# Self-attention: key tiles of six units added on GpSimd, k widened on ScalarE, two products of a batch moved

### Which function is being tuned?

```python
h1 = _ln(x, ln1_g, ln1_b)
x = _attn(h1, h1, a1_wq, a1_wk, a1_wv, a1_wo, a1_bo, d_q1, d_k1, d_v1, d_w1) + x
...
sim = jnp.einsum('bhid,bhjd->bhij', _fq(q, dq, 128.0, 8), _fq(k, dk, 128.0, 8)) * SCALE   # 16 heads of 16
attn = jax.nn.softmax(sim, axis=-1)
out = jnp.einsum('bhij,bhjd->bhid', _fq(attn, dw, 0.0, 8), _fq(v, dv, 128.0, 8))
out = out.transpose(0, 2, 1, 3).reshape(b, n, D)
return out @ wo + bo
```

### What does the change do?

GpSimd adds the two key tiles of `e` of units 0 to 5 into `folded`, and the sums of the first three pairs run on `folded` with half as many matmuls; the fourth pair runs on `e` as before. The widening of k to 16 bits moves from GpSimd to ScalarE. On TensorE the sums of the first three pairs come one or more places later (the third at the end of the turn) and the fourth product with v behind the k projection. VectorE's products 6 and 7 move from the end of a turn to behind the next turn's reciprocal. High and low parts of o and one half of v's widening also change places.

```diff
--- before.py
+++ after.py
@@ -254,6 +254,7 @@
 
     UNITS, HU = H // 2, 2
     PAIRS = UNITS // 2
+    FOLDED = 6
 
     XRING = 4
     ROWS = N * TT
@@ -301,6 +302,7 @@
         k16 = sc.sb("k16", [P, 2, 2, KT, N], F16)
         v16 = sc.sb("v16", [P, 4, TT, H // 2, 2, 32], F16)
         e = sc.sb("e", [P, 2, UNITS, HU, TT, N])
+        folded = sc.sb("folded", [P, FOLDED, HU, N])
         recip = sc.sb("recip", [P, QH])
         piece_a, piece_b = (sc.sb(n, [P, QH], BF16) for n in ("piece_a", "piece_b"))
         rest_a = sc.sb("rest_a", [P, QH])
...
@@ -405,12 +407,16 @@
                 def sums(t, j, pair):
                     if pair == 0:
                         hold(pe, s["recip_out"], t)
-                    pe.wait_ge(s["exp_out"], UNITS * t + 2 * pair + 2)
-                    for tt in range(TT):
+                    if 2 * pair < FOLDED:
+                        pe.wait_ge(s["fold_out"], FOLDED * t + 2 * pair + 2)
+                    else:
+                        pe.wait_ge(s["exp_out"], UNITS * t + 2 * pair + 2)
+                    for tt in range(1 if 2 * pair < FOLDED else TT):
                         for half in range(2):
                             for c in range(4):
-                                ins = nc.tensor.matmul(sums_ps[32 * c:32 * c + 32, 0:QH], sum_sel[:, pair, half, :],
-                                                       e[:, j % 2, 2 * pair + c // 2, c % 2, tt, half * QH:(half + 1) * QH],
+                                cols = slice(half * QH, (half + 1) * QH)
+                                moving = folded[:, 2 * pair + c // 2, c % 2, cols] if 2 * pair < FOLDED else e[:, j % 2, 2 * pair + c // 2, c % 2, tt, cols]
+                                ins = nc.tensor.matmul(sums_ps[32 * c:32 * c + 32, 0:QH], sum_sel[:, pair, half, :], moving,
                                                        start=pair == 0 and tt == 0 and half == 0,
                                                        stop=pair == PAIRS - 1 and tt == TT - 1 and half == 1)
                     ins.then_inc(s["sums_done"], 1)
@@ -502,17 +508,16 @@
                         scores(t, j, 1)
                     if prep:
                         project_q(t + 1, j + 1)
+                    if cur:
+                        scores(t, j, 2)
+                    if prep:
+                        project_k(t + 1, j + 1)
                     if done:
                         weigh(t - 2, j - 2, 3)
-                    if cur:
-                        scores(t, j, 2)
-                    if prep:
-                        project_k(t + 1, j + 1)
                     if quant:
                         spread(t - 1, j - 1, 0)
                         spread(t - 1, j - 1, 1)
                     if cur:
-                        sums(t, j, 0)
                         scores(t, j, 3)
                     if quant:
                         spread(t - 1, j - 1, 2)
@@ -523,7 +528,7 @@
                     if quant:
                         spread(t - 1, j - 1, 3)
                     if cur:
-                        sums(t, j, 1)
+                        sums(t, j, 0)
                         scores(t, j, 5)
                     if quant:
                         spread(t - 1, j - 1, 4)
@@ -534,7 +539,7 @@
                     if quant:
                         spread(t - 1, j - 1, 5)
                     if cur:
-                        sums(t, j, 2)
+                        sums(t, j, 1)
                     if quant:
                         weigh(t - 1, j - 1, 0)
                         spread(t - 1, j - 1, 6)
@@ -546,6 +551,8 @@
                         turn_z(t + 2, j + 2)
                     if quant:
                         weigh(t - 1, j - 1, 1)
+                    if cur:
+                        sums(t, j, 2)
                 run(pe, emit)
 
             @block.scalar
@@ -585,6 +592,12 @@
                         nc.scalar.activation(k8[:, m], k_ps[:, m], ACT.Identity, bias=k_share[:, m:m + 1],
                                              scale=k_mul[:, 0:1]).then_inc(s["k8_out"], 1)
 
+                def widen_k(t, j, h):
+                    if h == 0:
+                        act.wait_ge(s["k8_out"], KT * (t + 1))
+                        hold(act, s["scores_done"], UNITS * (t - 1))
+                    nc.scalar.activation(k16[:, j % 2, h], k8[:], ACT.Copy, scale=parity[:, h:h + 1]).then_inc(s["k16_out"], 1)
+
                 def widen_v(t, j, h):
                     if h == 0:
                         act.wait_ge(s["v8_out"], t + 1)
@@ -598,15 +611,16 @@
                         high_z(t + 1, j + 1)
                     if cur:
                         exp(t, j, 0)
+                        widen_v(t, j, 1)
                         exp(t, j, 1)
+                    if cur:
+                        exp(t, j, 2)
+                    if prep:
+                        round_q(t + 1, j + 1)
+                    if cur:
+                        exp(t, j, 3)
                     if done:
                         high_o(t - 2, j - 2)
-                    if cur:
-                        exp(t, j, 2)
-                    if prep:
-                        round_q(t + 1, j + 1)
-                    if cur:
-                        exp(t, j, 3)
                     if prep:
                         round_k(t + 1, j + 1)
                     if cur:
@@ -615,13 +629,15 @@
                         widen_q(t + 1, j + 1)
                     if cur:
                         exp(t, j, 5)
+                    if prep:
+                        widen_k(t + 1, j + 1, 0)
+                    if cur:
                         exp(t, j, 6)
                     if prep:
                         widen_v(t + 1, j + 1, 0)
+                        widen_k(t + 1, j + 1, 1)
                     if cur:
                         exp(t, j, 7)
-                    if prep:
-                        widen_v(t + 1, j + 1, 1)
                 run(act, emit)
 
             @block.vector
@@ -691,15 +707,17 @@
                         low_z(t + 1, j + 1)
                     if quant:
                         reciprocals(t - 1, j - 1)
+                    if done:
+                        quantise(t - 2, j - 2, 6)
+                        quantise(t - 2, j - 2, 7)
                     if turned:
                         moments_of(t + 2, j + 2)
                     if quant:
                         quantise(t - 1, j - 1, 0)
                         quantise(t - 1, j - 1, 1)
+                        quantise(t - 1, j - 1, 2)
                     if done:
                         low_o(t - 2, j - 2)
-                    if quant:
-                        quantise(t - 1, j - 1, 2)
                     if prep:
                         round_v(t + 1, j + 1)
                     if quant:
@@ -711,9 +729,6 @@
                         quantise(t - 1, j - 1, 5)
                     if turned:
                         normalise(t + 2, j + 2)
-                    if quant:
-                        quantise(t - 1, j - 1, 6)
-                        quantise(t - 1, j - 1, 7)
                 run(dve, emit)
 
             @block.gpsimd
@@ -732,12 +747,10 @@
                     hold(pool, s["spread_done"], UNITS * (t - 1))
                     nc.gpsimd.tensor_tensor(r_split[:, j % 2], rest_a[:], piece_b[:], ALU.add).then_inc(s["r_split_out"], 1)
 
-                def widen_k(t, j):
-                    pool.wait_ge(s["k8_out"], KT * (t + 1))
-                    hold(pool, s["scores_done"], UNITS * (t - 1))
-                    nc.gpsimd.nop(nofuse=True)
-                    for h in range(2):
-                        nc.gpsimd.tensor_scalar(k16[:, j % 2, h], k8[:], parity[:, h:h + 1], None, ALU.mult).then_inc(s["k16_out"], 1)
+                def fold(t, j, u):
+                    pool.wait_ge(s["exp_out"], UNITS * t + u + 1)
+                    hold(pool, s["sums_done"], PAIRS * (t - 1) + u // 2 + 1)
+                    nc.gpsimd.tensor_tensor(folded[:, u], e[:, j % 2, u, :, 0], e[:, j % 2, u, :, 1], ALU.add).then_inc(s["fold_out"], 1)
 
                 def flat_v(t, j):
                     pool.wait_ge(s["v8_out"], t + 1)
@@ -746,16 +759,21 @@
                     nc.gpsimd.tensor_copy(v_flat[:, j % 4], v8[:]).then_inc(s["v_flat_out"], 1)
 
                 def emit(t, j):
-                    turned, prep, quant = real(t + 2), real(t + 1), real(t - 1)
+                    turned, prep, cur, quant = real(t + 2), real(t + 1), real(t), real(t - 1)
                     if quant:
                         split_reciprocals(t - 1, j - 1)
                     if turned:
                         pool.wait_ge(s["var_out"], t + 3)
                         hold(pool, s["z_out"], t + 2)
                         nc.gpsimd.tensor_tensor(rstd[:], var_eps[:], half_power[:], ALU.pow).then_inc(s["rstd_out"], 1)
+                    if cur:
+                        for u in range(4):
+                            fold(t, j, u)
                     if prep:
```

(15 more changed lines are left out.)

### What did one profiled run look like?

How to read it: one execution, slowest core, us unless ns; L and a number is a source line. 1 busy time by engine, 2 the same in 40 slices (tenths; PEclk the granted TensorE clock), 3 DMA queues, 4 the chain that set the end, 5 groups by cost and what they waited for, 6 DMA issues and landing times. The chain is left out here.

```text
span 3661.8 us, 92213 instructions
## 1 busy us (share of the span) xinstructions
PE 3318.4 (91%) x35980; PEld 2308.7 (63%) x35980; DVE 2514.1 (69%) x4960; ACT 1970.7 (54%) x3545; POOL 1231.0 (34%) x1430
## 2 busy tenths in 40 slices
PE   5999999999998499999995799999999999937998
PEld 3666666666665377777774466666666666634665
DVE  4888888888887488788884466666666666534343
ACT  3777777777775366666661244444444444413333
POOL 3444444444442355555552122222222222130000
PEclk9999999999999799999997799999999999965555
DMA  1001100111010211111111101010101010002332
GB/s 46 31 31 34 34 31 31 34 34 31 31 34 19 58 55 56 60 55 55 56 57 55 43 28 41 27 41 28 41 27 41 28 41 24 20 12 79 100 101 90
DMA packets 95836, 159.01 MB, mean 43 GB/s; under 512 B 18519, under 2 KB 33452, under 8 KB 95020
## 3 DMA queue, kind: packets, MB, share of 16 engines
q1 hardware_dynamic: 95404, 153.12, 13.0%
HBM read 85.97 MB, written 67.11 MB: 42 GB/s over the span
## 5 line engine op out<-in xcount | busy, mean ns | idle before, releaser
L557 ACT ACTIVATE a_e<-a_scores_ps,a_score_mul 128x1024 f32<-128x1024 f32 x512 | 570.1, 1113 | 273.0 <-PE a_scores_ps L401 269.2
L661 DVE TENSOR_TENSOR a_p<-a_e,a_spread_ps 128x1024 uint8<-128x1024 f32 x512 | 605.7, 1214 | 140.6 <-PE a_spread_ps L424 140.6
L1574 ACT ACTIVATE ff_gate<-ff_g_ps,ff_bias_g 128x512 f32<-128x512 f32 x256 | 175.9, 687 | 553.5 <-PE ff_g_ps L242 553.1
L1620 DVE SCALAR_TENSOR_TENSOR ff_u<-ff_a_ps,ff_bias_a,ff_gate 128x512 f32<-128x512 f32 x256 | 191.8, 749 | 358.8 <-PE ff_a_ps L242 291.4
L1079 ACT ACTIVATE a_e<-a_scores_ps,a_score_mul 128x512 f32<-128x512 f32 x320 | 212.1, 683 | 152.7 <-PE a_scores_ps L991 151.9
L242 PE MATMUL ff_out_ps<-ff_w_hi,ff_u_hi 128*128 128x256 f16 x1024 | 279.1, 273 | 0.9 <-DVE ff_x L1639 0.9
L412 PE MATMUL a_sums_ps<-a_e,a_sum_sel 128*32 128x128 f32 x8192 | 279.3, 277 | 0.6 <-ACT a_e L557 0.6
L242 PE MATMUL ff_out_ps<-ff_w_hi,ff_u_lo 128*128 128x256 f16 x1024 | 279.1, 273 | 0.0
L242 PE MATMUL ff_out_ps<-ff_w_lo,ff_u_hi 128*128 128x256 f16 x1024 | 279.1, 273 | 0.0
L1193 DVE TENSOR_TENSOR a_p<-a_e,a_spread_ps 128x512 uint8<-128x512 f32 x320 | 208.9, 688 | 101.9 <-PE a_spread_ps L1013 101.9
L412 PEld LDWEIGHTS a_sums_ps<-a_e,a_sum_sel 128*32 128x32 f32 x8192 | 209.8, 110 | 34.8 <-issue 14.2
(11 more groups left out here) (326 smaller groups left out, 8655.6 us busy)
## 6 DMA issues: line engine op xcount, KB each, us to landing
a_xs<-x_dram SPq DMA_DIRECT2D x64, 256.0 KB, 2.6
x<-a_y SPq DMA_DIRECT2D x64, 256.0 KB, 2.0
a_x_ring<-x SPq DMA_DIRECT2D x64, 256.0 KB, 2.7
x<-a_x_ring SPq DMA_DIRECT2D x64, 256.0 KB, 2.7
ff_x<-x SPq DMA_DIRECT2D x32, 512.0 KB, 4.3
zw<-ff_z_wide SPq DMA_DIRECT2D x32, 512.0 KB, 5.0
l1c_z_ring<-zw SPq DMA_DIRECT2D x64, 256.0 KB, 3.0
out_dram<-l1c_y SPq DMA_DIRECT2D x64, 256.0 KB, 2.0
```

The costliest lines, as they stand in the source:

```text
L557: nc.scalar.activation(e[:, j % 2, u], scores_ps, ACT.Exp, scale=score_mul[:, 0:1]).then_inc(s["exp_out"], 1)
L661: nc.vector.tensor_tensor(p_bytes[u], e[:, j % 2, u], spread_ps[u % 2][:].unsqueeze(2).to_broadcast([P, HU, TT, N]), ALU.mult).then_inc(s[ ...
L1574: nc.scalar.activation(gate[:, f % 2], g_ps[f % 2][:], ACT.Gelu, bias=bias_g[:, f:f + 1], scale=1.0 / (SZ * SW)).then_inc(s["gate_out"], 1)
L1620: nc.vector.scalar_tensor_tensor(out=u[:, f % 2], in0=a_ps[f % 2][:], scalar=bias_a[:, f:f + 1], in1=gate[:, f % 2], op0=ALU.add, op1=ALU. ...
```

### How long did it take before?

| what | value |
|---|---|
| time, median of 3 runs | 3660.17 us (3659.93 to 3664.05) |
| the profiled execution's own time | 3663.64 us |
| its span | 3661.8 us |
| TensorE (PE) busy, whole span | 3318.4 us (91%) |
| VectorE (DVE) busy | 2514.1 us (69%) |
| ScalarE (ACT) busy | 1970.7 us (54%) |
| GpSimd (POOL) busy | 1231.0 us (34%) |
| in 600 to 1100 us (self-attention): PE, DVE, ACT, POOL busy of 500 us | 492.24, 438.03, 366.09, 220.06 |
| granted TensorE clock there | 1.00 of full speed |

### What was predicted before the run?

It took one chain per batch as the bound, TensorE's 7.10 us and VectorE's 10.33 us in turn (17.43 us). 0.42 - 0.2 = +0.2 us in about 62 turns, 14 us, gave 3674 us, range 3630 to 3706.

### What happened to the run time?

About level: a run takes 0.33% more time than it did.

| what | before | after |
|---|---|---|
| median of 7 runs, us | 3660.94 (3659.77 to 3664.05) | 3673.21 (3671.45 to 3674.67) |
| ratio | 1 | 1.0033, 95% interval 1.0022 to 1.0044 |
| span of the profiled execution, us | 3661.8 | 3672.8 |
| start of the first normalise of the steady turns / of the last one, us | 103.34 / 1131.70 | 100.34 / 1146.33 |
| one turn in between (59 of them), us | 17.43 | 17.73 |

The kernel became slower by 12.3 us. Filling the pipeline took 3.0 us less, 59 turns took 0.30 us more each, 17.6 us together, and behind the last normalise some 3 us came back: the loads that open the cross-attention stage are 11.7 us later (1214.32 against 1202.66). TensorE had 43 us less work per 500 us and the stage still got longer.

The account below looks back on a forecast made before the run.

Parts of the forecast that it names:

- a third thing: VectorE's products 6 and 7, moved late: said to fill its 2.1 us of waiting and never to have been on the chain.
- The first term: Third sums group, moved behind the transposes at the turn's end: adds 16 passes, 0.42 us, to TensorE's 7.10 us stretch.
- the second: Normalise on VectorE: with xb pushed later, 0.2 us of the 0.6 us between 1.62 and 1.02 us comes back, an estimate.
- The saved matmuls: 16 passes off each of three sums groups on TensorE, 1.25 us per batch; beside VectorE's stretch TensorE would only wait longer.
- a stretch in which VectorE works without a pause: From the first quantising product (809.32) to the end of normalise (819.65): 10.33 us, said to stay so.
- TensorE's stretch: From the end of normalise (802.22) to the first quantising product (809.32): 7.10 us in which TensorE leads and VectorE waits.
- GpSimd's additions fit beside the chain: Six additions on GpSimd of xb's size, 1.27 us each, without widening k: said to fit beside the chain.

### Why the prediction came true in time, and which of its steps failed

The forecast was 3674 us and the time 3673.21. The forecast was the sum of two terms, +0.42 us and -0.2 us per turn (a turn is one batch of the self-attention loop), and one claim that a third thing cost nothing. The first term is shown, the second had the right size for a wrong reason, and the claim was wrong.

That the time came out within 1 us is in part luck. The forecast had 0.2 us per turn over 62 turns, 14 us. Measured were 0.30 us over 59 turns, 17.6 us, of which some 6 us came back outside these turns, 3.0 us while the pipeline filled and some 3 us behind the last normalise, and neither was forecast.

**The saved matmuls buy nothing in the order of the kernel before: right.** The forecast said that two of the three lightened groups of sums stand beside a stretch in which VectorE works without a pause, so that TensorE only waits longer. With the sums of three pairs halved in the kernel before, 48 matmuls fewer per turn and everything else as it was, the kernel took 3659.68 us, 0.9995 of before (0.9986 to 1.0004); the wait of TensorE's weight load for z rose from 12.6 to 30.5 us per 500 us. This does not say what they are worth in another order.

**The third group, moved to the end of the turn, adds 0.42 us to TensorE's stretch: right.** It measured 0.44 us (transposes to last sums 1.68 us instead of 1.24), and the reciprocal waited 0.81 us for the last sums. With this group alone put ahead of the transposes, where TensorE waited for z, the time was 3646.85 us instead of 3673.21.

**The two late products are off the chain: wrong.** The forecast read VectorE's 2.1 us wait as room and said that filling it was free. With the products (and the fourth product with v) put back the kernel took 3644.90 us: the move had cost 28 us. The road is indirect. Between the reciprocal and the first product also stand the moments of the next batch, which end in `var_eps`; from it GpSimd makes rstd, which normalise needs. Behind two products `var_eps` ends at 818.03. GpSimd, which takes its steps in order, stood 0.9 us per turn on average ahead of rstd for it (25.1 us in 28 turns), and everything behind it came later: six additions, v's copy, and xb, the sum of x and the output bias. With rstd merely put behind four of the additions the time fell to 3651.05 us, with the products left where the change put them. The other 0.10 us per turn (17.34 against 17.25 us) is, by the traces, the product with v that stands directly ahead of the spreads; it was not moved alone.

**GpSimd's additions fit beside the chain, and normalise gets 0.2 us back: the size was right, the reason wrong.** Normalise fell from 1.62 to 1.38 us, 0.24. The forecast took 1.02 us as normalise's length without a neighbour, from an early batch; there it had v's copy on GpSimd beside it:

```profile
65.78 0.65 POOL L746 CAST a_v_flat<-a_v 128x512 f16<-128x512 int8 x1 [9.47 <-DVE a_v L677]
```

With nothing on GpSimd it took 0.73 us, in an early batch of the kernel that is the one before with only k's widening moved to ScalarE. In the traces normalise ends a fixed time behind the end of xb on GpSimd:

| kernel | xb ends | normalise starts | normalise ends | normalise's end behind xb's |
|---|---|---|---|---|
| before | 819.17 | 818.03 | 819.65 | 0.48 |
| the change | 828.03 | 827.13 | 828.51 | 0.48 |
| the change, late products put back | 808.01 | 807.48 | 808.47 | 0.46 |
| the change, rstd behind four additions | 812.97 | 812.46 | 813.44 | 0.47 |
| before, only k widened on ScalarE | 810.77 | 810.38 | 811.24 | 0.47 |

In each of these kernels this holds for all 60 turns of the steady part, within 0.46 to 0.49 us. Normalise is two instructions, and in the kernel before the first of them alone, in the turn of the table, is recorded with 1.29 us and ends 0.15 us behind xb:

```profile
818.03 1.29 DVE L649 TENSOR_SCALAR a_z<-a_xs,a_mean_var,a_rstd 128x256 f32<-128x256 f32 x1
```

So until xb ends VectorE is held, and counted as busy, and behind that end 0.48 us of normalise are left. Of the 1.62 us before, 0.89 us was such waiting; of the 1.38 us in the changed kernel, 0.65 us. The chain does not run down VectorE's unbroken row of work to normalise: it goes over to GpSimd and comes back through xb. In the changed kernel it runs from normalise's end over transposes, third and last sums, reciprocal (3.84 us), two products and the moments (3.41 us), 0.08 us to rstd, GpSimd's unbroken 9.92 us from 818.11 to 828.03, and 0.48 us: 17.73 us, the turn. So GpSimd's additions did not fit beside the chain; they are on it. In the kernel before the chain crossed at v: 7.10 us to the first product, 4.74 us to the rounded v (814.06), 5.59 us over v's copy, the widening of k, xb and normalise:

```profile
813.32 0.74 DVE L677 SCALAR_TENSOR_TENSOR a_v<-a_proj_ps,a_v_mul,a_wv_share 128x512 int8<-128x512 f32 x1
```

```profile
814.23 0.61 POOL L746 CAST a_v_flat<-a_v 128x512 f16<-128x512 int8 x1 [5.04 <-DVE a_v L677]
814.82 3.12 POOL L740 TENSOR_SCALAR a_k<-a_k,a_parity 128x512 f16<-128x512 int8 x2
817.90 1.27 POOL L763 TENSOR_TENSOR a_xb<-a_xs,a_bo_wide 128x512 f32<-128x512 f32 x1
```

The forecast followed VectorE's row, which also ends with normalise, and so it counted the wait for xb as normalise's own length. It had no reckoning of when xb ends, and called its 0.2 us an estimate. That 0.24 us came out was luck.

On the page "SBUF — State Buffer", section "Who interferes with whom", the Trainium skill says that GpSimd and a VectorE operation that uses both ports contend for one shared pair, and that the one that issues second "fully blocks". The traces agree: in the five kernels of the table normalise's end follows xb's end by 0.46 to 0.49 us, whether VectorE started 0.39 or 1.14 us before that end.

**The main cause, outright.** In the order of the kernel before, the matmuls that the additions replace were not what a turn waits for. What makes the turn longer is two moves that came with them: the third sums at the end of the turn, and the late products that hold up GpSimd's list by way of `var_eps`. The change without these two moves (and with the fourth product with v at its old place) takes 3635.10 us, 0.9927 of before (0.9911 to 0.9944); the moves turn 26 us of gain into 12 us of loss. How much of that gain is due to the additions, how much to k on ScalarE and how much to the other steps that changed places wasn't tried apart. With only k's widening moved in the kernel before the time was 3648.45 us, and TensorE no longer waited for z there; so behind that move the lighter sums may be worth something after all, which is not shown.

### What carries over to other kernels?

Before work is taken off an engine that looks full, find which of its instructions stand between two waits of the loop: 48 matmuls left out beside VectorE's work were worth nothing, and 16 matmuls moved out from behind the transposes 26 us. A wait of one engine is room only if nothing queued behind it feeds a third engine: here two products put into a 2.1 us wait delayed one instruction of 0.17 us, and through it 10 us of GpSimd's work in a fixed order. An unbroken row of busy time is not proof that this engine sets the pace, since an operation held by its neighbour is shown as a long one: compare its mean with the shortest of its kind, and see whether its end follows the neighbour's end.

### What did the runs show of the hardware?

- Normalise's pair on VectorE (128x256 f32, SBUF to SBUF, twice) took 0.73 us with GpSimd idle. Beside GpSimd's addition it ended 0.46 to 0.49 us behind the addition's end, and its recorded length ran from 0.86 to 1.62 us with nothing changed in it.
- An instruction on two elements per partition was held too: `var_eps` (128x2) took 0.17 us with GpSimd idle (817.86) and 0.60 us beside an addition (820.52 to 821.12, where the addition that began at 819.82 takes 1.27 us, to 821.09; that is the changed kernel with rstd behind four additions).
- The products, f32 from SBUF times f32 from PSUM, weren't slowed: 1211 ns on average in the changed kernel, where GpSimd's additions run beside six of the eight products of a turn, and 1214 before.
- Widening 128x512 int8 to f16 took 1566 ns on GpSimd with a multiplication, and 709 ns on ScalarE; a f32 addition of that size took 1273 ns on GpSimd.
